# The mask product of the last attention: 128 rows in place of one, in an eight-core layer kernel

## The chip, the cores and the metric

The kernel runs on all 8 cores of one Trainium2 chip, four cores on each of its two dies. Every core works on its own share of the output. A run's time is the device time of the slowest core, in microseconds (us); the runs shown are executions of the same compiled program.

## The reference

The reference is one gated layer of four steps on `x` (8 sequences of 100 tokens, 256 wide) with a context of 361 tokens, 192 wide:

```python
x = x + tanh(g_xattn[0]) * cross_attention(layernorm(x), ctx)            # 8 heads of 64
x = x + tanh(g_ffn[0])   * recurrent_ffn(layernorm(x))                   # gated cell, 8 steps
x = x + tanh(g_xattn[1]) * perceiver_attention(ctx, layernorm(x), mask)  # 4 heads of 64
x = x + tanh(g_ffn[1])   * mixture_of_experts(layernorm(x))              # 32 experts, 4 chosen, 1 shared
```

The third step is the one that matters here. Its latents are the 100 tokens, its keys are the 361 context tokens and the 100 latents, and the mask hides context tokens:

```python
attn = einsum('bhid,bhjd->bhij', rmsnorm(q) * SCALE, rmsnorm(k))
full_mask = pad(mask, ((0, 0), (0, m)), constant_values=True)
attn = where(full_mask[:, None, None, :], attn, -finfo.max)
attn = softmax(attn, axis=-1)
```

## The kernel before

The recurrent cell makes the sequences depend on each other, so every core computes the first attention and the cell for all 8 sequences, one after the other, and then the third and fourth step for its own sequence alone. Products of the first attention and of the experts split each factor into a high and a low part of type fp32r (three products in place of one); the rest of TensorE's work is fp32. All waits are semaphores that are written out by hand, and each engine's order of work is the order of its code.

TensorE's part (`@block.tensor`) has four stretches. First come the pairs of heads of the first attention, `for p in range(HEADS0 // 2)`, with the projections, transposes and cell gates of other sequences laid between them by `around0`. Then the rest of that stage follows (`AFTER0`). Then comes the tail that this document is about, for the core's own sequence:

- `hx`, the last cell output, in bank 2: a product of `twos` and `bo_row`, both on one partition (L720), then the token part (L723) and the cell part (L736).
- `context_values(0)` and `(1)` (L731).
- `mask_to(2)` and `mask_to(3)`: for a head `h`, a bf16 product of `onesb` (1 x 100, all ones) and `maskb` (1 x 484) that puts the mask's row into all 100 rows of the bank of head `h` (L726). It opens the bank's sum (`start=True`); the scores are added to it later.
- The transposes of the normalised tokens `zN` (L747), after a wait for VectorE.
- `mask_to(0)` and `mask_to(1)`, which wait for `hx` to have left bank 2.
- Latent projections with `Wlat` (L761, L771, L761), scores of the four heads (L777), transposes of the probabilities (L798), their products with the values (L807), the output product (L816) and three products that keep TensorE at work (L705).
- The experts, in nine groups of four (L515 to L517, L857, L866), up to the end.

The mask itself is made early. SyncE loads it as bytes into `mask8` (L349), behind the other weights of the third step and ahead of the experts' first group (L318). GpSimd, at the sequence `b == 2`, sets `maskb`: the padding columns to -1e30, the 100 latent columns to 0, and the 361 context columns to `mask8 * 1e30 - 1e30`, so 0 where a token counts and -1e30 where it doesn't (L476 to L478). GpSimd also makes the first attention's `Wo` split (L454, L455) and the square roots of the norms (L388).

Of the kernel before, what the change touches and what calls it, by code (L numbers as in the profile page):

```python
# [6 lines left out]
S = 100  # L7
# [4 lines left out]
L = 361  # L12
# [9 lines left out]
NK1 = LP + S  # L22
# [57 lines left out]
def build(nc, x, consts_in, ctx, ctx_t, mask, rows, w0, wo0, wffn, wlat, wctx, wo1, wrt, wmoe, ident_in, out):  # L80
    F = mybir.dt.float32
    R = mybir.dt.float32r
    BF16 = mybir.dt.bfloat16
# [4 lines left out]
    with ExitStack() as stack, ExitStack() as early, ExitStack() as late:  # L88
        def sb(name, shape, dt=F, where=stack):
            return where.enter_context(nc.sbuf_tensor(name, shape, dt))  # L90
# [13 lines left out]
        nhalf = sb("nhalf", [128, 16])  # L104
        twos = sb("twos", [1, S])
        bo_row = sb("bo_row", [1, D])
        onesb = sb("onesb", [1, S], BF16)
        mask8 = sb("mask8", [1, L], mybir.dt.uint8)
        maskb = sb("maskb", [1, NK1], BF16)
        bob = sb("bob", [S, 2, D])  # L110


# [40 lines left out]
        def chunks(ap, k):  # L153
            return ap.rearrange("p (k n) -> p k n", k=k)
# [71 lines left out]
        def part(g, p):  # L226

            return w_raw[SLOT[g]][:, p * PART:(p + 1) * PART]
# [68 lines left out]
        SB1 = [bank[2], bank[3], bank[0], bank[1]]  # L297
# [8 lines left out]
        @block.sync  # L306
        def _(sp):
            def load_ct(b):
                s = b % 2
                if b >= 2:  # L310
                    sp.wait_ge(ct_split, b - 1)
                sp.dma_start(cT[:, s, :, :], chunks(ctx_t[b], KD)).then_inc(ld_ct[s], 16)

            def load_half(slot, g, i, done):
                sp.dma_start(slot[:, i * HALF:(i + 1) * HALF], w0[g, i]).then_inc(done[i], 16)

            def load_group(g):
                sp.dma_start(w_raw[SLOT[g]][:, :], wmoe[g, :, :]).then_inc(ld_we[g], 16)  # L318

            def load_down(g):  # L320
                sp.wait_ge(downd, g - 4)
                sp.dma_start(part(g, 2), wmoe[g, :, 2 * PART:3 * PART]).then_inc(ld_wd[g - 5], 16)

            sp.dma_start(X[:, 0:2, :], chunks(x[:, 0:2 * D], 2)).then_inc(ld_x, 16)
            sp.dma_start(ident[:, :], ident_in).then_inc(ld_x, 16)
            load_ct(0)
            load_half(raw_k, 0, 0, ld_wk)
            load_half(raw_q, 2, 0, ld_wq)
            for i in range(2):
                sp.dma_start(raw_v[:, i * HALF:(i + 1) * HALF], w0[1, i]).then_inc(ld_wv, 16)  # L330
            load_half(raw_k, 0, 1, ld_wk)
            load_half(raw_q, 2, 1, ld_wq)
            load_ct(1)
            sp.dma_start(consts[:, :], consts_in).then_inc(ld_small, 16)
            sp.dma_start(bob[:, 0, :], rows[0:D].partition_broadcast(S)).then_inc(ld_small, 16)
            sp.dma_start(bob[:, 1, :], rows[2 * D:3 * D].partition_broadcast(S)).then_inc(ld_small, 16)
            sp.dma_start(bo_row[:, :], rows[D:2 * D].partition_broadcast(1)).then_inc(ld_small, 16)
            sp.dma_start(X[:, 2:NB, :], chunks(x[:, 2 * D:NB * D], NB - 2)).then_inc(ld_xrest, 16)

            load_ct(2)  # L340
            sp.dma_start(WF[:, :, :, :], wffn.rearrange("p (g k n) -> p g k n", g=8, k=KD)).then_inc(ld_wf, 16)
            sp.wait_ge(k_split, 2)
            sp.dma_start(raw_k, wo0).then_inc(ld_wo, 16)
            sp.dma_start(ctok, chunks(ctx, LT)).then_inc(ld_ctok, 16)
            sp.dma_start(Wctx[:, :, :], chunks(wctx, KD)).then_inc(ld_l1, 16)
            sp.dma_start(Wlat[:, :, :], chunks(wlat, KD)).then_inc(ld_l1, 16)
            sp.dma_start(Wo1[:, :, :], chunks(wo1, KD)).then_inc(ld_l1, 16)
            sp.dma_start(Wrt[:, :, :], chunks(wrt, KD)).then_inc(ld_l1, 16)
            sp.dma_start(mask8[:, :], mask).then_inc(ld_mask, 16)  # L349

            sp.wait_ge(q_split, 2)
            sp.wait_ge(wv_split, 1)
            sp.wait_ge(wo_split, 1)
            load_group(0)
            for b in range(3, NB):
                load_ct(b)

            sp.wait_ge(j1, J1.done(("k", NB - 1, H0 // 2 - 1)))
            for g in range(1, 3):
                load_group(g)  # L360
            sp.wait_ge(j1, J1.done(("kt", LT - 1)))
            load_group(3)
            sp.wait_ge(vcd, LT)
            load_group(4)
            for g in range(5, NGROUPS):
                sp.wait_ge(w_low, 2 * (g - 5) + 2)
                sp.dma_start(w_raw[SLOT[g]][:, 0:2 * PART], wmoe[g, :, 0:2 * PART]).then_inc(ld_we[g], 16)
                if g >= 7:
                    load_down(g - 2)
            load_down(NGROUPS - 2)  # L370
            load_down(NGROUPS - 1)
            sp.wait_ge(summed, 1)
            sp.dma_start(out, Xo[:, :]).then_inc(stored, 16)
            sp.wait_ge(stored, 16)

        @block.gpsimd
        def _(pool):
# [11 lines left out]

            pool.memset(nhalf[:, :], -0.5).then_inc(init, 1)  # L390
            pool.memset(unit[:, :], 1.0).then_inc(init, 1)
            pool.memset(onesb[:, :], 1.0).then_inc(init, 1)
            pool.memset(twos[:, :], 2.0).then_inc(init, 1)

            def split_ct1():
# [105 lines left out]
        def _(pe):  # L501
# [221 lines left out]
                pe.matmul(hx, xT2o[:, k, :], WF[:, WO_, k, :], start=False, stop=False)  # L723

            def mask_to(h):
                pe.matmul(SB1[h][0:S, 0:NK1], onesb[:, :], maskb[:, :], start=True, stop=False)  # L726

            def context_values(i):
                dst = (bank[6], bank[6], bank[7])[i][:, i % 2 * I1:(i % 2 + 1) * I1]
# [9 lines left out]
            context_values(1)  # L739
            pe.wait_ge(mask_set, 3)  # L740
            mask_to(2)
            mask_to(3)

            def turn_to(dsts, src):
# [7 lines left out]
            turn_to(ZT, zN).then_inc(ztd, 1)  # L752
            pe.wait_ge(thd, 1)
            mask_to(0)
            mask_to(1)
            pe.wait_ge(zt_v, 1)
# [759 lines left out]
```

## Time and profile before

| | before |
|---|---|
| median of 3 runs | 292.86 us (291.94 to 293.08) |
| the profiled execution | 294.21 us |
| its slowest core (core 3) | span 291.4 us |
| its other cores | spans 285.1 to 289.6 us |
| TensorE busy, core 3 | 276.9 us, 95% of the span |
| VectorE, ScalarE, GpSimd busy | 62%, 50%, 19% |

The profile's spans are counted on each core from its first instruction to its last; the profiled execution is 2.8 us longer than the span of its slowest core. TensorE's granted clock stands beside each stretch as a share of full speed: 1.00 is 2.4 GHz, 0.50 is 1.2 GHz, and a value between them is a mean over both.

### The profile page before, as it was taken

The numbers are of one execution on the slowest core, as the hardware profiler recorded it, in microseconds if no ns is written. First come the engines' busy times: TensorE is split into PE (matmuls) and PEld (weight loads), VectorE is DVE, ScalarE is ACT, GpSimd is POOL, SyncE is SP. The second block draws the span as 40 slices with busy tenths as digits, with TensorE's granted clock in tenths as the row PEclk, the third lists the DMA queues.
The fourth block names the chain that finished last, engine by engine and source line by source line (L and its number), as shares of the span: only waits on it lengthen the run. The fifth ranks groups of instructions, "written<-read, shape, count | busy, mean of one in ns | idle before, by whom it ended". The sixth has DMA issues, their size and how long they took to land.

```text
span 291.4 us, 5515 instructions; the slowest of 8 cores (285.1 to 291.4 us)
## 1 busy us (share of the span) xinstructions
PE 276.9 (95%) x2078; PEld 219.1 (75%) x2078; DVE 181.8 (62%) x425; ACT 146.9 (50%) x374; POOL 56.6 (19%) x73
## 2 busy tenths in 40 slices
PE   6789989999999999999999999999899988999996
PEld 2457758879888888988988888878875655777774
DVE  1767697567776864777564664458644465976740
ACT  1564745554565465464556455466542252846430
POOL 0190611300170310122040040027340200000000
PEclk9999999999999999999999999999997799999999
DMA  5999561010001001000000000009350066293200
GB/s 122 263 241 311 208 255 67 2 51 2 0 12 41 4 0 53 0 2 1 2 2 1 1 2 2 0 0 329 124 201 0 0 234 273 71 315 120 72 0 14
DMA packets 5763, 24.78 MB, mean 85 GB/s; under 512 B 885, under 2 KB 1314, under 8 KB 4458
## 3 DMA queue, kind: packets, MB, share of 16 engines
q1 hardware_dynamic: 5738, 24.44, 25.6%
q8 instruction: 16, 0.26, 0.4%
q14 instruction: 9, 0.07, 0.1%
HBM read 24.34 MB, written 0.10 MB: 84 GB/s over the span
## 4 chain that ended last, share of the span: by engine, by line
PE 74%; DVE 10%; issue 6%; DMA 5%; ACT 3%; POOL 1%; POOLq 0%; SPq 0%; DVEq 0%
PE bank L515 11%; PE bank L516 8%; PE bank L517 8%; PE bank L539 6%; PE bank L591 6%; PE bank L589 5%; PE bank L866 5%; PE bank L556 5%; PE bank L526 5%; DMA w_raw<-in_wmoe 3%; DMA ident<-in_ident_in 2%; DVE v L1190 2%; PE bank L617 2%; PE bank L618 2%; PE bank L629 2%
## 5 line engine op out<-in xcount | busy, mean ns | idle before, releaser
L920 ACT ACTIVATE P<-bank,nmax 100x361 f32<-100x361 f32 x64 | 35.5, 560 | 43.5 <-DVE nmax L1162 43.5
L388 POOL TENSOR_TENSOR RS<-MV,nhalf 100x1 f32<-100x1 f32 x18 | 11.1, 619 | 164.0 <-DVE MV L1119 157.8
L1162 DVE TENSOR_REDUCE nmax<-bank 100x1 f32<-100x361 f32 x64 | 31.0, 526 | 4.4 <-PE bank L556 4.3
L1126 DVE TENSOR_TENSOR kT0L<-bank,kT0H 128x362 fp32r<-128x362 f32 x32 | 17.1, 534 | 20.5 <-ACT kT0H L900 20.4
L1239 DVE TENSOR_TENSOR wL<-w_raw,wH 128x1024 fp32r<-128x1024 f32 x18 | 21.9, 1246 | 11.4 <-ACT wH L900 8.6
L1168 DVE COPY PTs<-bank 128x300 f32<-128x300 f32 x32 | 14.9, 466 | 21.9 <-PE bank L526 20.7
L539 PE MATMUL bank<-PTs,v 128*64 128x100 f32 (+1 forms) x384 | 23.6, 257 | 2.2 <-DVE v L1190 1.1
L591 PE MATMUL bank<-cell,WF 128*128 128x100 f32 x168 | 25.6, 275 | 0.0
L539 PEld LDWEIGHTS bank<-PTs,v 128*64 128x64 f32 (+1 forms) x384 | 17.4, 136 | 10.8 <-issue 5.9
L589 PE MATMUL bank<-xT,WF 128*128 128x100 f32 x168 | 25.2, 273 | 0.2 <-DVE cell L1228 0.2
L589 PEld LDWEIGHTS bank<-xT,WF 128*128 128x128 f32 x168 | 23.0, 191 | 0.9 <-issue 0.4
L526 PE MATMUL bank<-ident,P 100*128 100x100 f32 x192 | 22.5, 251 | 0.3
L591 PEld LDWEIGHTS bank<-cell,WF 128*128 128x128 f32 x168 | 22.1, 192 | 0.0
L526 PEld LDWEIGHTS bank<-ident,P 100*128 100x128 f32 x192 | 18.8, 142 | 2.2 <-ACT P L920 1.2
L900 ACT ACTIVATE PTs<-bank 128x300 f32<-128x300 f32 (+1 forms) x42 | 18.6, 442 | 2.7 <-PE bank L857 2.7
L900 ACT ACTIVATE wH<-w_raw 128x1024 fp32r<-128x1024 f32 x18 | 18.4, 1058 | 0.8 <-DMA w_raw<-in_wmoe 0.8
L866 PE MATMUL bank<-w_raw,PTs 128*100 128x256 f32 x72 | 16.8, 379 | 0.0
L900 ACT ACTIVATE kT0H<-bank 128x362 fp32r<-128x362 f32 x32 | 15.0, 473 | 3.0 <-PE bank L618 3.0
L515 PE MATMUL bank<-wH,oTh 128*100 128x512 f32 x36 | 15.8, 440 | 0.7 <-DVE oTl L1398 0.7
L866 PEld LDWEIGHTS bank<-w_raw,PTs 128*100 128x100 f32 x72 | 11.8, 166 | 3.5
L515 PE MATMUL bank<-cTH,W0H 128*128 128x362 f32 x32 | 13.4, 418 | 1.1 <-DVE W0H L1138 1.1
L517 PE MATMUL bank<-wH,oTl 128*100 128x512 f32 x36 | 14.1, 393 | 0.0
(231 smaller groups left out, 649.6 us busy)
## 6 DMA issues: line engine op xcount, KB each, us to landing
w_raw<-in_wmoe SPq DMA_DIRECT2D x5, 1536.0 KB, 8.6
w_raw<-in_wmoe SPq DMA_DIRECT2D x4, 1024.0 KB, 8.7
cT<-in_ctx_t SPq DMA_DIRECT2D x8, 362.0 KB, 7.4
WF<-in_wffn SPq DMA_DIRECT2D x1, 2048.0 KB, 19.1
w_raw<-in_wmoe SPq DMA_DIRECT2D x4, 512.0 KB, 3.7
w_raw<-in_w SPq DMA_DIRECT2D x6, 256.0 KB, 7.8
Wlat<-in_wlat SPq DMA_DIRECT2D x1, 768.0 KB, 8.8
X<-in_x SPq DMA_DIRECT2D x1, 600.0 KB
```

The costliest lines, as they stand in the source:

```text
L515: pe.matmul(dst, w[0], v[0], start=start, stop=False)
L516: pe.matmul(dst, w[0], v[1], start=False, stop=False)
L517: return pe.matmul(dst, w[1], v[0], start=False, stop=stop)
L526: m = pe.transpose(bank[4 + g % 2][:, i * S:(i + 1) * S], P[:, g % 3, i * 128:(i + 1) * 128], ident[0:S, 0:S])
L539: m = pe.matmul(bank[7][e * DH:(e + 1) * DH, c * S:(c + 1) * S], v0[0:k, b % 2, i, h * DH:(h + 1) * DH], PTs[0:k, e, i * S:(i + 1) * S], s ...
L589: pe.matmul(part, WF[:, g, k, i * 128:(i + 1) * 128], xT2[:, b % 2, k, :], start=k == 0, stop=False)
L591: m = pe.matmul(part, WF[:, OVER_CELL + g, k, i * 128:(i + 1) * 128], cell2[:, b % 2, k, :], start=False, stop=k == KD - 1)
L866: m = pe.matmul(TOTAL[0:S, 0:D], PTs[:, g % 2, i * S:(i + 1) * S], w[:, i * D:(i + 1) * D], start=g == i == 0, stop=g == NGROUPS - 1 and i ...
L900: return act.activation(dst, src, ACT.Copy, scale=scale)
L920: act.activation(P[:, g % 3, 0:L], SBANK[g % AHEAD][0:S, 0:L], ACT.Exp, bias=nmax[:, g:g + 1], accum_out=esum[:, g:g + 1]).then_inc(expd, 1)
L1162: dve.tensor_reduce(nmax[:, g:g + 1], SBANK[g % AHEAD][0:S, 0:L], AX.X, ALU.max, negate=True).then_inc(maxed, 1)
L1239: dve.tensor_tensor(wL[n % HALVES][:, :, :], chunks(part(g, p), KD), wH[n % HALVES][:, :, :].bitcast(F), ALU.subtract).then_inc(w_low, 1)
```

## The change

The mask is loaded onto all 128 partitions, and `maskb` is made on all of them. The row of ones becomes a 128 x 100 matrix of 1/128, so the product sums 128 equal shares of the mask's row. It is still one matmul of 484 columns for each head, at the same four places. Instructions neither move nor change in number; one DMA and four GpSimd instructions cover 128 partitions in place of one.

```diff
-        onesb = sb("onesb", [1, S], BF16)
-        mask8 = sb("mask8", [1, L], mybir.dt.uint8)
-        maskb = sb("maskb", [1, NK1], BF16)
+        shareb = sb("shareb", [128, S], BF16)
+        mask8 = sb("mask8", [128, L], mybir.dt.uint8)
+        maskb = sb("maskb", [128, NK1], BF16)
...
-            sp.dma_start(mask8[:, :], mask).then_inc(ld_mask, 16)
+            sp.dma_start(mask8[:, :], mask[0].partition_broadcast(128)).then_inc(ld_mask, 16)
...
-            pool.memset(onesb[:, :], 1.0).then_inc(init, 1)
+            pool.memset(shareb[:, :], 1.0 / 128).then_inc(init, 1)
...
             def mask_to(h):
-                pe.matmul(SB1[h][0:S, 0:NK1], onesb[:, :], maskb[:, :], start=True, stop=False)
+                pe.matmul(SB1[h][0:S, 0:NK1], shareb[:, :], maskb[:, :], start=True, stop=False)
```

## Rows read from the trace of the kernel before

**Rows 1.** The page's slices, line of TensorE's granted clock (40 slices of 7.3 us).

```profile
PEclk9999999999999999999999999999997799999999
```

**Rows 2.** Windows from L720's start to the end: cores 0, 1, 3 to 7.

```profile
core 0: us, PE busy (x) PEld busy (x) DVE busy (x) ACT busy (x) POOL busy (x), PEclk, DMA share, GB/s
214.34:286.56 72.22, 66.94 (x355) 45.68 (x354) 42.48 (x105) 31.26 (x56) 3.14 (x4) 1.00 0.33 114
...
212.81:285.16 72.35, 66.92 (x355) 45.68 (x354) 42.49 (x105) 31.27 (x56) 3.13 (x4) 1.00 0.32 111
...
216.22:291.43 75.21, 70.06 (x355) 47.55 (x354) 42.58 (x105) 31.27 (x56) 3.14 (x4) 0.95 0.30 106
...
214.54:288.09 73.55, 68.52 (x355) 46.83 (x354) 42.58 (x105) 31.27 (x56) 3.14 (x4) 0.97 0.33 112
...
214.34:289.55 75.21, 70.09 (x355) 47.53 (x354) 42.57 (x105) 31.25 (x56) 3.13 (x4) 0.95 0.32 106
...
214.10:287.80 73.70, 68.57 (x355) 47.05 (x354) 42.59 (x105) 31.23 (x56) 3.14 (x4) 0.98 0.32 112
...
213.65:286.03 72.38, 66.98 (x355) 45.71 (x354) 42.48 (x105) 31.26 (x56) 3.13 (x4) 1.00 0.32 111
```

**Rows 3.** Timeline of TensorE on core 3: start us, us, instruction [idle before <- releaser].

```profile
216.22 0.67 PE L720 MATMUL bank<-bo_row,twos 1*100 1x256 f32 x2
...
221.40 0.61 PE L726 MATMUL bank<-maskb,onesb 1*100 1x484 bf16 x2
222.28 0.39 PE L747 MATMUL bank<-ident,zN 100*128 100x100 f32 x2 [0.28 <-DVE zN L1122]
222.60 0.94 PE L726 MATMUL bank<-maskb,onesb 1*100 1x484 bf16 x2
223.48 2.03 PE L761 MATMUL bank<-Wlat,zT 128*100 128x256 f32 x4
225.30 1.87 PE L771 MATMUL bank<-zT,Wlat 128*128 128x100 f32 x8
```

**Rows 4.** The same timeline on core 1.

```profile
219.84 1.08 PE L761 MATMUL bank<-Wlat,zT 128*100 128x256 f32 x4
220.76 1.03 PE L771 MATMUL bank<-zT,Wlat 128*128 128x100 f32 x8
```

**Rows 5.** Windows, same columns as rows 2: core 3 (three rows), core 5, core 4.

```profile
219.40:222.70 3.30, 3.02 (x12) 1.35 (x12) 2.09 (x7) 0.77 (x2) 0.56 (x1) 1.00 0.00 0
222.70:229.60 6.90, 6.90 (x22) 4.34 (x22) 1.67 (x5) 1.63 (x4) 1.01 (x1) 0.51 0.00 0
233.00:236.30 3.30, 2.81 (x21) 1.79 (x21) 2.79 (x9) 3.30 (x11) 0.00 (x0) 1.00 0.25 52
...
220.80:227.70 6.90, 6.90 (x22) 4.34 (x22) 1.65 (x5) 1.63 (x4) 1.01 (x1) 0.51 0.00 0
...
222.60:226.00 3.40, 3.40 (x15) 2.43 (x13) 1.01 (x3) 0.81 (x3) 1.01 (x1) 0.50 0.00 0
```

**Rows 6.** Groups of weight loads, core 3, 216 to 224 us: busy us, mean ns.

```profile
L723 PEld LDWEIGHTS bank<-WF,xT2o 128*100 128x100 f32 x4 | 0.6, 166 | 0.5 <-issue 0.4
...
L726 PEld LDWEIGHTS bank<-maskb,onesb 1*100 1x100 bf16 x4 | 0.3, 118 | 0.5 <-issue 0.3
```

**Rows 7.** Timeline of GpSimd on core 3.

```profile
38.77 1.40 POOL L388 TENSOR_TENSOR RS<-MV,nhalf 100x1 f32<-100x1 f32 x1 [2.49 <-DVE MV L1119]
...
83.25 0.79 POOL L424 TENSOR_SCALAR scratch<-xT,consts 128x200 f32<-128x200 f32 x1
...
85.18 1.22 POOL L478 TENSOR_SCALAR maskb<-mask 1x361 bf16<-1x361 uint8 x1
97.81 0.57 POOL L388 TENSOR_TENSOR RS<-MV,nhalf 100x1 f32<-100x1 f32 x1 [11.41 <-DVE MV L1119]
```

**Rows 8.** DMA issues, 22 to 48 us, core 3: KB each, us to landing.

```profile
Wo<-in_wo SPq DMA_DIRECT2D x1, 256.0 KB, 10.1
Wrt<-in_wrt SPq DMA_DIRECT2D x1, 32.0 KB, 11.8
```

## Prediction

> **What bounds the kernel now.** TensorE is busy for 95% of core 3's span, so first I looked at what sets its speed. The page's line of the granted clock is full in every slice but two, the 31st and 32nd, where it stands at 7 tenths [rows 1]. Those slices hold the tail after the recurrent cell. Second I took that tail core by core, in windows from the start of the instruction L720 to the end of the span [rows 2]. The work is the same on every core (355 matmul records), and no core waits for another. Cores 0, 1 and 7 need 72.22 to 72.38 us for it at a mean clock of 1.00 (core 2, not shown, lies between them). Cores 3 and 5 need 75.21 us at 0.95, core 4 needs 73.55 at 0.97, core 6 needs 73.70 at 0.98. So a fall of the clock costs 75.21 - 72.30 = 2.91 us where it is long and 73.55 - 72.30 = 1.25 to 73.70 - 72.30 = 1.40 us where it is short; it strikes four cores of eight here, the slowest among them.
>
> Third, the place. On core 3 the clock is at 0.51 from 222.70 to 229.60, on core 5 from 220.80 to 227.70, and on core 4 at 0.50 from 222.60 to 226.00 [rows 5]. Core 3's timeline shows what TensorE did before: a one-row product (L720), later two one-row mask products from 221.40, a gap of 0.28 us, two transposes, and two more mask products from 222.60, in which the clock falls [rows 3]. The products behind them pay: the first `Wlat` product takes 2.03 us on core 3 and 1.08 on core 1, where the clock held, the next one 1.87 against 1.03 [rows 3, 4].
>
> Fourth, why there. Plain busy time doesn't explain it. In the stretch ahead of the fall TensorE was busy 3.02 of 3.30 us; from 233.00 to 236.30, among the transposes of the probabilities, it was busy for less, 2.81 of 3.30, and the clock stayed at 1.00 [rows 5]. What sets the first stretch apart is that many of its columns go through the array with one row in use of 128, in the 1x484 records [rows 3]. My reading is therefore that the clock follows how much of the array works, and that the mask products count there as almost nothing. That the same code falls on some cores and not on others I take as a matter of where each core stands when the chip looks.
>
> **The change part by part.** *The clock.* All four mask products get 128 rows at unchanged places. By my reading the stretch then holds no one-row work but L720's two records, and the fall disappears on the cores that have it. That takes 2.91 us from core 3 (291.43 to 288.52), 2.91 from core 5 (289.55 to 286.64), 1.25 from core 4 (288.09 to 286.84) and 1.40 from core 6 (287.80 to 286.40), while cores 0 (286.56), 1 and 7 stay. Core 3 remains the last, since it starts L720 at 216.22 and core 1 at 212.81 [rows 2]. The bounds of this term on core 3 are 0 (the clock doesn't care for rows) and -2.91; I take -2.91, because the busier stretch fell and the less busy one didn't.
>
> A rule speaks against this. The Trainium skill, page "TensorE: Matmul & The Clock Gate", Part 1, describes a monitor that sets the clock by how busy TensorE has lately been, and its advice is to avoid pauses between bursts of matmuls; of how many rows a matmul uses it says nothing in this connection. By that rule the change gives nothing, and the profiled execution stays at 294.21 us; the pair of windows in rows 5 speaks against it.
>
> *The mask products themselves.* Each streams 484 columns before and after. Only the weight load could grow: 118 ns for 1x100 in bf16, 166 ns for 128x100 in fp32, the nearest row with 128 rows [rows 6]. Four loads of at most 0.05 us more make 0 to 0.2 us, most of it beside running matmuls. A gain isn't excluded either, but what could shrink is no more than the loads' own 4 x 0.118 = 0.5 us. I take 0, since the load has the same 100 columns and the same type.
>
> *GpSimd.* The instruction on the bytes goes from 1x361 (1.22 us) to 128x361. A 128x200 instruction takes 0.79 us, which is 3.9 ns an element of one partition, against 3.4 for the one-partition instruction [rows 7]; so partitions cost nothing here, and 128x361 at 3.9 ns is 1.43 us at most. What follows on GpSimd waits for VectorE after 11.41 us of idle time [rows 7], so 0.2 us more ends in that gap. If the cover were gone, it would cost those 0.2 us once. The three memsets stand in the same gap or ahead of the first load's landing. I take 0.
>
> *The DMA.* One packet of 361 bytes becomes 128 of them, behind `Wrt` and ahead of a wait of SyncE's for GpSimd. Nobody needs the mask itself before GpSimd's 85 us. What counts is what shares the DMA engines: the first attention's `Wo`, for which GpSimd waits. Nearest row: `Wrt`, 32 KB in small packets, took 11.8 us to land, where the 256 KB ahead of it took 10.1 [rows 8]. Small packets thus cost a landing up to 1.7 us more, and from below nothing. Behind `Wo`'s split GpSimd had 2.49 us idle ahead of its next square root at 38.77 [rows 7], so a delay of 1.7 ends there. I take 0.
>
> *Sum.* Against the profiled execution: 294.21 - 2.91 + 0 + 0 + 0 = 291.3 us (span 288.52 and the 2.78 us around it). The median of the runs, 292.86, is 1.35 below the profiled execution, so the median run's slowest core paid less. Two cases bound it. If that core was late like core 3 but had a short fall, it would stand at 288.52 + 1.3 + 2.78 = 292.6, near the median, and the change takes it to 291.3. If it was a core like 5 with a long fall, it stood at 289.55 + 2.78 = 292.3, and after the change the last is core 4, at 286.84 + 2.78 = 289.6. The median after lies between 289.6 and 291.3. I choose **290.6 us**, a little over the middle, because one core of eight was late in the execution that I can see.
>
> **The rivals.**
>
> *1. The clock goes by busy time, not by rows.* Then the falls stay where they are and only the small terms act: 292.9 us, the median of before. For it speaks that each core's fall stands around short waits (0.28 us ahead of the transposes [rows 3]) which the change keeps; the skill's rule above is this one. Against it stand the two windows of rows 5. 11 in 100.
>
> *2. The fall moves.* With the mask products counted, the emptiest stretch is a later one, between 233 and 243 us with its transposes and waits, and the clock falls just ahead of the dense expert products. A fall as short as core 4's, 3.40 us at 0.50, then costs half of itself, 1.7 us. On the core that sets the time this gives 290.6 + 1.7 = 292.3 us. Against it: the stretch from 233.00 to 236.30 kept 1.00 on core 3, and three more cores went through the whole tail without a fall [rows 2, 5]. 4 in 100.
>
> *3. Slower, through the mask's packets.* The 128 packets hold up the landing of `Wo`, GpSimd's split of it ends late, the square root at 38.77 follows late, VectorE stands behind that, and TensorE behind VectorE, on every core. It decides from a delay of 2.49 us on [rows 7]; each us above it is a us lost. To come out over 0.5% slower in spite of the gain it needs 2.49 + 2.3 + 1.46 = 6.3 us, where 2.3 is the gain forecast (292.86 - 290.6). As an outer bound, a whole landing of `Wrt` more (11.8 us [rows 8]) would cost 9.3 us: 299.9 us. For it: the mask's load is issued while `Wo` is still coming in. Against it: the nearest row gives 1.7 us. 3 in 100.
>
> That the change doesn't do what it says has no room: the same four products, with 128 rows, stand at the same places.
>
> **How the numbers follow.** My forecast, no fall of the clock in the tail on any core, has 82 in 100, and its own range is 289.4 to 292.0: 0.2 below the lower case of the sum, and 0.7 above the upper one for a core that comes later than core 3 or for the weight loads. 0.5% of 292.86 is 1.46 us, about what a measurement of this kernel can tell from no change: faster ends at 291.4. The forecast lies below that in some 83 of 100, since its upper case, 291.3, is close to the line. Faster: 0.82 x 0.83 = 0.68. Same: the other 0.14, rival 1 with 0.11 and rival 2 with 0.04, 0.29. Slower: rival 3, 0.03. The range reaches from 289.3 to 292.9, to take in rival 2 and the middle of rival 1; it leaves out rival 3, half of rival 1 and the forecast's own edges.
>
> **What would show it.** Right: in the profile after, the mean clock from L720 to the end is 1.00 on all eight cores, each tail lasts 72.2 to 72.5 us, the first `Wlat` product takes 1.1 us on every core, and the cores' spans then differ only by what they differed at L720's start. The mask products stand as 128*100 with unchanged time, GpSimd's instruction on the bytes takes under 1.5 us, and the square root near 38.8 us isn't late. Wrong: a core with a clock under 1.00 between the first mask product and the `Wlat` products (rival 1), or after 233 us (rival 2); or L720's start later on all cores by the same amount (rival 3). If all tails are 72.3 us and the median is still over 291.4, then the step from the profiled execution to the median was wrong: late cores, not falls, set the time.

## The result and the profile after

Over 18 runs each on the same chip, the median goes from 292.15 us to 291.05 us (289.60 to 292.34). The ratio is 0.9964, 95% interval [0.9948, 0.9980]. The gain of 1.10 us is 0.38%: the interval excludes no change, but the gain is less than the 0.5% that the prediction drew as its line for faster. 291.05 lies inside the range, 0.45 us above the 290.6 forecast; as a gain it is 1.10 us where 1.55 (from 292.15) to 2.3 (from 292.86) was forecast. The profiled execution went from 294.21 us to 290.97 us, for a reason that is only partly the change, as will be seen. A few executions of some kernels were slower as a whole, most of them with one die at a lower clock, and are left out of every median, count and ratio here.

The spans and mean granted clocks of the profiled execution after, all eight cores:

```profile
core 0: 284.9 us, clock 1.000
core 1: 287.6 us, clock 1.000
core 2: 288.4 us, clock 1.000
core 3: 286.2 us, clock 1.000
core 4: 286.8 us, clock 1.000
core 5: 285.5 us, clock 1.000
core 6: 285.6 us, clock 1.000
core 7: 289.0 us, clock 1.000
```

In this execution no core has a fall. The windows from L720's start to the end, core 0 (earliest), core 3 and core 7 (latest; columns as in [rows 2]):

```profile
212.66:284.87 72.21, 66.81 (x355) 45.69 (x354) 42.49 (x105) 31.26 (x56) 3.14 (x4) 1.00 0.31 111
...
213.73:286.16 72.43, 66.91 (x355) 45.71 (x354) 42.47 (x105) 31.26 (x56) 3.13 (x4) 1.00 0.31 111
...
216.61:289.03 72.42, 66.91 (x355) 45.72 (x354) 42.47 (x105) 31.27 (x56) 3.13 (x4) 1.00 0.32 111
```

All eight tails last 72.19 to 72.43 us at 1.00; core 3's was 75.21 at 0.95 [rows 2]. What is left between the cores is where they start: 212.66 to 216.61, a spread of 3.95 us, more than a long fall costs.

TensorE's timeline on core 7, at the place of [rows 3]:

```profile
221.78 0.61 PE L726 MATMUL bank<-maskb,shareb 128*100 128x484 bf16 x2
222.66 0.39 PE L747 MATMUL bank<-ident,zN 100*128 100x100 f32 x2 [0.28 <-DVE zN L1122]
222.89 0.57 PE L726 MATMUL bank<-maskb,shareb 128*100 128x484 bf16 x2
223.63 1.08 PE L761 MATMUL bank<-Wlat,zT 128*100 128x256 f32 x4 [0.16 <-DVE zT L1358]
224.55 1.03 PE L771 MATMUL bank<-zT,Wlat 128*128 128x100 f32 x8
```

And the two windows of core 7 that answer to [rows 5]:

```profile
219.80:223.10 3.30, 3.02 (x12) 1.41 (x12) 2.09 (x7) 0.76 (x3) 0.56 (x1) 1.00 0.00 0
223.10:230.00 6.90, 6.61 (x41) 4.31 (x40) 2.86 (x9) 2.08 (x6) 2.02 (x2) 1.00 0.00 0
```

The first is busy for the same 3.02 of 3.30 us as the stretch ahead of core 3's fall, the gap of 0.28 us included, and now the 6.90 us behind it run at 1.00 where core 3 had 0.51. The first two mask products take 0.61 us as before; the `Wlat` products take 1.08 and 1.03 us, where the fallen core had 2.03 and 1.87 [rows 3].

The small terms: the weight load of the mask products (core 7, groups by line), GpSimd's timeline on core 7, and the DMA issues of core 7 between 22 and 48 us:

```profile
L726 PEld LDWEIGHTS bank<-maskb,shareb 128*100 128x100 bf16 x4 | 0.4, 124 | 0.3 <-issue 0.3
```

```profile
39.19 1.40 POOL L388 TENSOR_TENSOR RS<-MV,nhalf 100x1 f32<-100x1 f32 x1 [2.49 <-DVE MV L1119]
...
85.57 1.21 POOL L478 TENSOR_SCALAR maskb<-mask 128x361 bf16<-128x361 uint8 x1
```

```profile
w_raw<-in_wo SPq DMA_DIRECT2D x1, 512.0 KB, 9.9
...
mask<-in_mask SPq DMA_DIRECT2D x1, 45.1 KB, 13.2
...
Wrt<-in_wrt SPq DMA_DIRECT2D x1, 32.0 KB, 13.4
```

Four weight loads grew by 6 ns each, 118 to 124 [rows 6]. GpSimd's instruction on the bytes takes 1.21 us on 128 partitions and took 1.22 on one [rows 7]. The first attention's `Wo`, for which GpSimd's split waits, is the row of 512 KB, loaded into `w_raw` (L343). It lands in 9.9 us on this core and in 7.0 to 10.8 us on the eight cores; before it took 6.9 to 11.6 us, and 9.6 on core 3. The row of 256 KB in [rows 8] has the same short name but is the output weight of the third step (L347). The square root behind the split still has 2.49 us of idle time ahead of it.

### The profile page after: what moved, and what is told of

The parts are those of the page before. It is cut to its first block, busy times and chain, and to the rows that moved or that the text cites. A ratio compares the mean times of both kernels' runs of the same rounds, so it can differ in the third digit from the quotient of the medians.

```text
span 289.0 us, 5515 instructions; the slowest of 8 cores (284.9 to 289.0 us)
## 1 busy us (share of the span) xinstructions
PE 274.0 (95%) x2078; PEld 217.4 (75%) x2078; DVE 182.1 (63%) x425; ACT 146.9 (51%) x374; POOL 56.6 (20%) x73
## 4 chain that ended last, share of the span: by engine, by line
PE 73%; DVE 10%; issue 6%; DMA 5%; ACT 3%; POOL 2%; POOLq 0%; SPq 0%; DVEq 0%
PE bank L515 11%; PE bank L516 8%; PE bank L517 8%; PE bank L539 6%; PE bank L591 6%; PE bank L589 5%; PE bank L866 5%; PE bank L556 5%; PE bank L526 5%; DMA w_raw<-in_wmoe 3%; DMA ident<-in_ident_in 2%; DVE v L1190 2%; PE bank L617 2%; PE bank L618 2%; PE bank L629 2%
## 5 line engine op out<-in xcount | busy, mean ns | idle before, releaser
L539 PEld LDWEIGHTS bank<-PTs,v 128*64 128x64 f32 (+1 forms) x384 | 17.4, 136 | 10.8 <-issue 5.9
```

What stands on the lines that cost most here:

```text
L539: m = pe.matmul(bank[7][e * DH:(e + 1) * DH, c * S:(c + 1) * S], v0[0:k, b % 2, i, h * DH:(h + 1) * DH], PTs[0:k, e, i * S:(i + 1) * S], s ...
```

## The experiments

The table counts, over the runs of each kernel, the core runs (one core in one run) whose mean granted clock was under 0.998. A fall of 3.4 us to half speed leaves 0.994 or less; shorter ones, seen in the last microsecond of some profiled cores (0.999), are not counted. The ratio is to the kernel before, on the same chip; the first line takes all runs of before that stand beside the experiments.

| kernel | core runs with a fall | slowest core had one | median us | ratio [95%] |
|---|---|---|---|---|
| before | 304 of 696 (44%) | 84 of 87 runs | 292.2 | |
| the change | 15 of 144 (10%) | 11 of 18 | 291.05 | 0.9964 [0.9948, 0.9980] |
| e1, load alone | 43 of 96 (45%) | 11 of 12 | 291.60 | 0.9993 [0.9964, 1.0022] |
| e2, 32 rows | 26 of 88 (30%) | 8 of 11 | 291.61 | 0.9992 [0.9962, 1.0022] |
| e3, one row, twice | 57 of 88 (65%) | 11 of 11 | 293.33 | 1.0051 [1.0015, 1.0087] |
| e4, mask loaded later | 9 of 96 (9%) | 8 of 12 | 290.61 | 0.9964 [0.9941, 0.9987] |
| e5, the change again | 9 of 96 (9%) | 5 of 12 | 290.82 | 0.9955 [0.9930, 0.9980] |
| e6, fill | 4 of 48 (8%) | 2 of 6 | 290.59 | 0.9937 [0.9912, 0.9962] |
| e7, quarters | 47 of 96 (49%) | 12 of 12 | 292.24 | 0.9998 [0.9978, 1.0018] |
| e8, fill and quarters | 30 of 88 (34%) | 10 of 11 | 291.43 | 0.9963 [0.9935, 0.9991] |
| e9, no copy | 14 of 88 (16%) | 8 of 11 | 291.65 | 0.9986 [0.9952, 1.0019] |
| e10, no copy, fill | 5 of 72 (7%) | 5 of 9 | 291.56 | 0.9958 [0.9929, 0.9986] |
| e11, no copy, fill, start | 1 of 48 (2%) | 1 of 6 | 290.94 | 0.9940 [0.9912, 0.9968] |
| e12, fill, start | 1 of 72 (1%) | 1 of 9 | 290.73 | 0.9933 [0.9909, 0.9958] |

**Rows or busy time: e1, e2, e3.** The theory is that the clock follows the rows in use, the rival that it follows busy time. e1 keeps the change's load and GpSimd work and gives the product back its single row:

```diff
-            pool.memset(shareb[:, :], 1.0 / 128).then_inc(init, 1)
+            pool.memset(shareb[:, :], 1.0).then_inc(init, 1)
-                pe.matmul(SB1[h][0:S, 0:NK1], shareb[:, :], maskb[:, :], start=True, stop=False)
+                pe.matmul(SB1[h][0:S, 0:NK1], shareb[0:1, :], maskb[0:1, :], start=True, stop=False)
```

> The mask is loaded and made on 128 partitions as in the change, but the product reads one row of it, as before. If the rows of the product are what holds the clock (my theory), four or so cores of eight have a tail of 73.5 to 75.2 us again, and the time is that of before within 0.3%. If the mask's 128 packets cost something of their own (rival: they delay the landing of Wo), it is slower than before by that price, 0.3 to 1 us. If the load or the GpSimd work were what helped, it would be about 1 us faster, like the change.

e2 is the same with `1.0 / 32` and `[0:32, :]`.

> The change with 32 rows of 1/32 in place of 128 of 1/128. If the clock follows how much of the array works, a product of 32 rows counts for a quarter: some cores still fall, fewer than the half of before, perhaps one or two of eight, and the time lies between before and the change (0.3 to 0.8 us under before). If any product that isn't a single row is enough, it equals the change. If rows don't count at all, it equals before.

e3 starts from the kernel before and doubles the one-row product, so that TensorE is busier:

```diff
-                pe.matmul(SB1[h][0:S, 0:NK1], onesb[:, :], maskb[:, :], start=True, stop=False)
+                for n in range(2):
+                    pe.matmul(SB1[h][0:S, 0:NK1], onesb[:, :], maskb[:, :], start=n == 0, stop=False)
```

> Before, with each one-row mask product issued twice into the same sum (the mask then counts -2e30 in place of -1e30): TensorE is busier, but no more rows work. By the rival that the clock goes by busy time, the falls vanish and the tail is 72.3 + 0.8 us on all cores, so the time is 0.3 to 1 us under before. By my theory the stretch with little of the array at work grows longer: at least as many cores fall as before, the tail is 0.8 us longer, and the time is 0.8 to 1.5 us over before.

Measured: e1 is back at the falls (45%) and the time of before. e2 lies between in falls (30%), and its time can't be told from before. e3 has more falls than before (65%) and is slower. e1's core 0, windows and timeline of TensorE:

```profile
213.98:289.07 75.09, 70.10 (x355) 47.59 (x354) 42.56 (x105) 31.23 (x56) 3.13 (x4) 0.95 0.31 110
...
220.60:227.40 6.80, 6.80 (x22) 4.27 (x20) 1.74 (x5) 1.49 (x4) 1.01 (x1) 0.50 0.00 0
```

```profile
220.35 0.86 PE L726 MATMUL bank<-maskb,shareb 1*100 1x484 bf16 x2
221.14 2.03 PE L761 MATMUL bank<-Wlat,zT 128*100 128x256 f32 x4
```

e3's core 1, windows and timeline:

```profile
217.30:220.60 3.30, 3.30 (x14) 1.63 (x14) 2.09 (x7) 0.70 (x3) 0.56 (x1) 1.00 0.00 0
...
220.70:227.50 6.80, 6.80 (x22) 4.39 (x22) 1.33 (x4) 1.18 (x4) 1.01 (x1) 0.50 0.00 0
```

```profile
219.19 1.01 PE L727 MATMUL bank<-maskb,onesb 1*100 1x484 bf16 x4
...
220.46 1.61 PE L727 MATMUL bank<-maskb,onesb 1*100 1x484 bf16 x4
222.00 2.03 PE L762 MATMUL bank<-Wlat,zT 128*100 128x256 f32 x4
```

The profiles also show the place. The clock fell in or right behind the mask products on 12 of 24 profiled cores with one row (before, e1, e3), on 2 of 8 with 32 rows (e2), and on none of 80 with 128 rows (the change, e4 to e12).

The e3 rows settle it. TensorE is busy for all of the 3.30 us ahead, and the clock still goes to 0.50: half speed, with `Wlat` at 2.03 us again. In the change the same stretch is busy 3.02 of 3.30 and keeps 1.00. The rule of the Trainium skill that rival 1 stood for (page "TensorE: Matmul & The Clock Gate", Part 1) speaks of busy time alone; these windows differ from it, and the measurement decides.

**The load of the mask: e4**, with the load of the 128 packets moved behind the first group of the experts' weights:

```diff
-            sp.dma_start(mask8[:, :], mask[0].partition_broadcast(128)).then_inc(ld_mask, 16)
             ...
             load_group(0)
+            sp.dma_start(mask8[:, :], mask[0].partition_broadcast(128)).then_inc(ld_mask, 16)
```

> The change, with the mask's load issued behind the experts' first group, so that its 128 packets no longer share the engines with Wo. If they cost nothing, as I predicted, it equals the change within 0.2%. If they delay Wo's landing and with it VectorE on some cores, it is 0.3 to 1 us faster than the change.

Measured: 0.9964, the change's own ratio. The cores without a fall have a mean span of 286.44 us in e4 and 286.42 in the change. The packets cost nothing that can be measured.

**The falls that stay: e5, e6.** About one core run in ten still falls. e5 is the change, run again to find where.

> The change once more, as it is, beside the next three on the same chip. By my theory about a tenth of the core runs still show a clock under 1.00, and the profile shows where: at the start of the program, or in the tail behind the latent projections. Ratio to before 0.995 to 0.998. If those are rival 2 (falls moved), they stand between 233 and 243 us on the slowest core, or 14 to 27 us behind L720's start.

Two places appear in the profiles of e4 and e5. The first is the start of the program on cores whose data come late. e5's core 0, timeline of TensorE and window:

```profile
4.33 5.94 PE L678 MATMUL bank<-P 100*100 100x512 f32 x8
10.67 0.54 PE L604 MATMUL bank<-ident,XN 100*128 100x100 f32 x4 [0.40 <-DVE XN L1122]
12.26 0.47 PE L515 MATMUL bank<-cTH,W0H 128*128 128x362 f32 x1 [1.05 <-DVE W0H L1138]
```

```profile
12.40:15.80 3.40, 3.40 (x15) 3.40 (x16) 1.45 (x3) 1.42 (x2) 0.33 (x1) 0.51 0.95 222
```

Waits and transposes come first, and then the clock falls under the first key projection, which came at 12.26 us here. All four profiled cores that fell at the start (one each in e4, e5, e6, e8) had it at 12.2 us or later, but three as late (e4's core 5, e7's cores 3 and 5) kept the clock. The second place is the transposes of the probabilities. Windows of e4's core 1:

```profile
229.90:233.40 3.50, 2.90 (x21) 1.84 (x21) 2.95 (x10) 3.50 (x11) 0.00 (x0) 1.00 0.24 53
233.40:236.90 3.50, 3.50 (x33) 2.57 (x34) 0.76 (x2) 0.44 (x2) 0.00 (x0) 0.51 0.96 337
```

That is rival 2's place and length: the stretch of transposes and waits, then 3.50 us at 0.51. The tail of 73.7 us puts its cost at 1.3 us, where the rival reckoned 1.7. It stood on one profiled core of e4 and one of e7.

e6 puts three mask products, read by nobody, between those transposes:

```diff
             for h in range(H1):
+                if h < 3:
+                    pe.matmul(bank[6][0:S, 0:NK1], shareb[:, :], maskb[:, :], start=True, stop=True)
                 pe.wait_ge(expd1, h + 1)
```

> The change, with one more 128-row product of 484 columns ahead of the transposes of the first three heads' probabilities, into a bank that is free there (its result isn't read). If the falls that are left stand in that stretch, they get rarer: under 6 core runs in 100 in place of 10, and the time is 0.2 to 0.5 us under the change. If they stand at the start of the program, the count stays near 10 in 100 and the time is that of the change or up to 0.4 us over it, for the added products.

Measured: 0.9937, falls in 8% of core runs against the change's 10%, too few runs to tell these apart. No profiled core with the fill (40) fell in that stretch, but only two of 40 without it did, so it is not shown that the fill removes these falls.

**Late cores: e7 to e11.** The tails now are alike, so what makes a core late lies earlier. One cause is the start: in the change's profile the first key projection begins at 9.15 us on core 0 and at 12.09 on core 7. Another shows on VectorE. GpSimd's and VectorE's timelines of the change's core 2, where the span is 288.4 us:

```profile
32.56 1.89 POOL L454 TENSOR_TENSOR Wo0H<-w_raw,unit 128x1024 fp32r<-128x1024 f32 x1 [2.01 <-DMA w_raw<-in_wo]
34.53 2.37 POOL L455 TENSOR_TENSOR Wo0L<-w_raw,Wo0H 128x1024 fp32r<-128x1024 f32 x1
...
34.54 2.65 DVE L1174 COPY spare<-esum 100x512 f32<-100x512 f32 x1
```

That copy takes 0.43 us in its other places. Here it starts 0.01 us behind the second instruction of GpSimd's split of `Wo` and ends 0.29 us behind it; on each of the eight cores it ends about 0.3 us behind the split. In the change's profile four cores have it at 1.57 to 2.65 us (1, 2, 4, 7), and they take 204.4 to 205.2 us from the first key projection to L720; the other four, with 0.62 to 0.65 us (a short wait too, not the undisturbed copy for which e7's expectation takes it), take 202.8 to 203.5. The same four cores are the ones on which the split had to wait for `Wo` to land (0.91 to 2.01 us, above for core 2), so the stretch goes back to a late landing. That the stretch makes the core late is a correlation so far, and e7 and e9 were to test it. e7 cuts GpSimd's two instructions into quarters, so that the copy has less to wait for:

```diff
-            own_result(pool.tensor_tensor(halves[0], wide, unit[:, 0:1].broadcast_to(list(wide.shape)), ALU.mult))
-            pool.tensor_tensor(halves[1], wide, halves[0].bitcast(F), ALU.subtract).then_inc(wo_split, 1)
+            quarters = [slice(i * 256, (i + 1) * 256) for i in range(4)]
+            for q in quarters:
+                own_result(pool.tensor_tensor(halves[0][:, q], wide[:, q], unit[:, 0:1].broadcast_to([128, 256]), ALU.mult))
+            for q in quarters:
+                m = pool.tensor_tensor(halves[1][:, q], wide[:, q], halves[0][:, q].bitcast(F), ALU.subtract)
+            m.then_inc(wo_split, 1)
```

> The change, with GpSimd's two instructions for the split of Wo cut into quarters. Theory: the cores are late at L720's start because VectorE's copy of the inverse sums (0.63 us where it is alone) stands up to 2.65 us while GpSimd's long instruction runs; with quarters it ends by 0.6 us later at most, the late cores gain 0.5 to 2 us and the time is 0.3 to 1 us under the change. If the lateness comes from the first loads alone, or if VectorE waits for the whole row of quarters, the time is that of the change.

e8 is e7 with e6's fill.

> The change with the fill products and the quarters together. By my theory the two gains add, 0.5 to 1.5 us under the change, a ratio to before of 0.990 to 0.995; if neither place matters, the ratio is that of the change.

Both missed. The copy is short again (0.43 to 0.89 us), but e7's time is that of before and e8's only that of the change. e7's core 2, timelines of GpSimd, VectorE and TensorE, and the window behind:

```profile
33.03 2.94 POOL L456 TENSOR_TENSOR Wo0H<-w_raw,unit 128x256 fp32r<-128x256 f32 x4 [3.32 <-DMA w_raw<-in_wo]
36.05 3.68 POOL L458 TENSOR_TENSOR Wo0L<-w_raw,Wo0H 128x256 fp32r<-128x256 f32 x4
39.69 0.55 POOL L388 TENSOR_TENSOR RS<-MV,nhalf 100x1 f32<-100x1 f32 x1
...
40.27 0.41 DVE L1126 TENSOR_SCALAR XN<-X,MV,RS 100x256 f32<-100x256 f32 x1 [2.51 <-POOL RS L388]
...
42.20 1.27 PE L543 MATMUL bank<-PTs,v 128*64 128x100 f32 x12 [3.29 <-DVE v L1194]
```

```profile
40.80:47.60 6.80, 5.41 (x32) 5.09 (x33) 4.54 (x11) 3.13 (x8) 0.00 (x0) 0.50 0.76 278
```

The split now takes 6.7 us (33.03 to 39.73) where the change's core 2 needs 4.3 (32.56 to 36.90). The square root follows without the idle time that used to stand ahead of it, VectorE waits 2.51 us, TensorE 3.29, and the clock is at 0.50 from 40.8 to 47.6 us. It is rival 3's chain, step by step, released by a longer split and not by the mask's packets. Three profiled cores of e7 fell there (1, 2 and 6), the three whose split had waited longest for `Wo` (2.53 to 3.50 us).

e9 puts a product with ones in the place of the copy:

```diff
-                dve.tensor_copy(inverse[:, :].rearrange("p (h d) -> p h d", d=DH),
-                                esum[:, g0:g0 + H0].unsqueeze(2).broadcast_to([S, H0, DH])).then_inc(recd, 1)
+                if b == 0:
+                    dve.wait_ge(init, 4)
+                dve.tensor_tensor(inverse[:, :].rearrange("p (h d) -> p h d", d=DH),
+                                  esum[:, g0:g0 + H0].unsqueeze(2).broadcast_to([S, H0, DH]),
+                                  unit[0:S, 0:1].unsqueeze(2).broadcast_to([S, H0, DH]), ALU.mult).then_inc(recd, 1)
```

> The change, with VectorE's copy of the inverse sums written as a product with 1.0 (a TENSOR_TENSOR, which in the traces so far never stretched beside GpSimd's split of Wo). Theory: the copy's stretch of up to 2.65 us is what makes single cores late at 33 to 37 us; the product takes 0.6 to 0.7 us on every core, the cores whose copy was stretched gain 0.5 to 2 us, and the time is 0.3 to 1 us under the change. Rival: it stretches like the copy, or the late cores are late from the first loads alone; then the time is that of the change.

e10 is e9 with e6's fill.

> The same with the three fill products ahead of the transposes of the probabilities: no fall of the clock behind L720's start on any core, some at the start of the program left; 0.1 to 0.4 us under the run without the fill.

e11 adds a product, read by nobody, to the program's start:

```diff
+                if key == BEFORE0[0]:
+                    pe.matmul(bank[3][0:S, 0:256], P[:, 0, 0:S], P[:, 1, 0:256], start=True, stop=True)
```

> The same with one more product of 256 columns in the gap of about 1 us ahead of the first key projection. By my theory the falls at 12 to 13 us that are left on late cores go, the count of core runs with a clock under 1.00 drops below 4 in 100, and the time is 0.1 to 0.5 us under the run without it. If the added product delays the early cores and the falls stay, it is up to 0.4 us slower.

The theory that only a copy stretches is refuted. VectorE's timeline of e9's core 7:

```profile
34.30 2.54 DVE L1176 TENSOR_TENSOR spare<-esum,unit 100x512 f32<-100x512 f32 x1
```

The product stretches as well, and takes 0.69 us in the other sequences, where the copy took 0.43. The cores without a fall are 0.6 us longer (287.02 against 286.42). e10 and e11 carry the same product: falls are 7% and 2%, and their times can't be told from e9's or from the change's.

**e12** leaves out what e9 brought and keeps the change, e6's fill and e11's product at the start.

> The change with the three fill products in the tail and the one at the start, and VectorE's copy as it was. By my theory the falls that the change leaves (about a tenth of the core runs) drop under 4 in 100, as in the run with the product in place of the copy, and nothing is added elsewhere: a ratio to before of 0.990 to 0.994, the best of these kernels. If the falls that are left cost nothing, because other late cores set the time, the ratio is the change's, 0.995 to 0.998.

Measured: falls in 1 of 72 core runs, 290.73 us, ratio 0.9933 [0.9909, 0.9958]. Its ratio is the lowest here, but the interval overlaps that of the change, so a lead over it is not shown. Falls are rarer than in the change (15 of 144); which of the two additions does that isn't told apart. With almost no fall left the slowest core's span still averages 288.4 us, 1.8 above the mean core: what is left there is lateness. e12's core 5, timeline of TensorE at the start, with the added product third:

```profile
2.51 7.66 PE L678 MATMUL bank<-P 100*100 100x512 f32 x10 [2.51 <-DVE P L1136]
10.00 0.51 PE L604 MATMUL bank<-ident,XN 100*128 100x100 f32 x4
10.35 0.60 PE L685 MATMUL bank<-P 100*100 100x256 f32 x2
10.59 0.52 PE L515 MATMUL bank<-cTH,W0H 128*128 128x362 f32 x1
```

## Why the prediction was right in its mechanism and too large in its size

**The clock term, right.** The falls at the mask products are gone on all profiled cores, and e1 to e3 show that it is the rows: the same places and the same columns with one row bring them back, more columns of one row make them more frequent, and 32 rows stand between. That a core falls in some runs and not in others stays unexplained; "where each core stands when the chip looks" was not tested.

The pair of windows in [rows 5] was weaker evidence than it was taken for: e4's core 1 fell behind the same later stretch, busy for 2.90 of 3.50 us.

**The small terms: right in size, one of them for a wrong reason.** Mask products: 4 x 6 ns, against 0 to 0.2 us. GpSimd: 1.21 us, under the 1.43 estimated. DMA: no delay of `Wo` shows, and e4 shows that no cost is left. But the 2.49 us of idle time that was to take up a delay [rows 7] is no cover. Core 3 before, timelines of GpSimd and VectorE:

```profile
33.89 2.40 POOL L455 TENSOR_TENSOR Wo0L<-w_raw,Wo0H 128x1024 fp32r<-128x1024 f32 x1
...
35.19 1.38 DVE L1174 COPY spare<-esum 100x512 f32<-100x512 f32 x1
...
38.48 0.15 DVE L1119 TENSOR_SCALAR MV<-MV 100x1 f32<-100x1 f32 x1
```

The split ends at 36.29 us, VectorE's copy at 36.57, and from there VectorE works without a pause up to `MV`, for which the square root at 38.77 waits. On core 0 the split ends at 34.44 us and the square root starts at 36.92, again 2.5 us later. So on such a core a later split moves the square root and VectorE with it, from the first us of delay on. That nothing was lost is owed to the landing of `Wo`, which shows no delay, and not to the idle time; here the prediction had luck.

**Rival 1** is refuted by e3. **Rival 2** got a small part: the clock did fall in its place on two profiled cores. It is one of the two places where the remaining falls were seen. **Rival 3** did not happen here. Its chain is as described, since e7 set it off; its condition, a delay above the 2.49 us, fails with the cover.

**The step from the profiled execution to the median failed.** The two cases that were to bound it both took a whole fall from the slowest core and let nothing but falls and one late core stand behind it. The gain came out at 1.10 us, and its parts say why. Falls: the slowest core had one in 84 of 87 runs of before, long (a mean clock under 0.99) in 44 of them; after the change it still had one in 11 of 18, of which one was long. Lateness: in the other 7 runs the slowest core had none and was slowest all the same. The mean over all cores' spans falls by 0.8 us (287.5 to 286.7) and that over the slowest cores by 1.0 (290.1 to 289.1), much less than the 2.91 us of a long fall. In the profile after, the last core is 7, which starts L720 3.95 us behind core 0 and loses nothing in the tail. I had taken the starts of one execution as the kernel's own ("one core of eight was late"); core 3, late at 216.22 before [rows 2], starts at 213.73 after. So the sum against the profiled execution, 291.3 for 290.97 measured, was also met partly by chance: it assumed core 3 would stay last.

By its own words the prediction names this outcome: all tails at 72.3 us with a median near the 291.4 line means that late cores set the time. The median stayed under that line, by 0.35 us, and the 292.15 measured for before beside it put the gain on the "same" side.

In the profile after, of the 3.95 us by which core 7 starts L720 behind core 0, 2.94 are there at the first key projection and 1.01 come after it. What stays open is why some cores get their data later, and how much of the 1.01 us the stretched copy costs: no run here removed the stretch without adding something else.

## What to carry to other kernels

A product with one row in use, ahead of dense work, can halve the clock of what follows even where TensorE never pauses; filling the 128 rows with equal shares of the same row costs nothing measurable here. But a fall that shows on four cores of a profile is worth its length to the median only if no other core is nearly as late, so compare where the cores start the stage before booking it. Idle time ahead of an instruction takes up a delay only if what ends it doesn't itself hang on the delayed work. So before booking it, or cutting a long instruction into pieces, follow the wait back to its start.

## What the runs showed of the hardware

- **Rows in use count for the granted clock.** With TensorE busy for all of 3.30 us, about 1 us of it with one row in use, the clock went to 0.50 (e3); busy 3.02 of 3.30 with 128 rows in that place, it stayed at 1.00 (the change). Core runs with a fall: 44 to 45% with one row, 30% with 32, 9 to 10% with 128 (the change, e4, e5).
- **Some VectorE instructions stand still beside a long GpSimd instruction.** The copy of 100x512 took 2.65 us against 0.43, until 0.29 us behind the end of GpSimd's instruction; a product with two operands in SBUF (the on-chip memory) stretched the same way (2.54 us). The Trainium skill, page "SBUF — State Buffer", section "SBUF: two separate sides", describes a pair of SBUF ports that VectorE and GpSimd share: the instruction that starts first holds it to its end, and one of the other engine that needs it waits. It counts VectorE instructions with two SBUF inputs among these. Both rows agree with it.
- **GpSimd's time does not grow with partitions** for the instruction on the bytes: 1.22 us on one, 1.21 on 128.
- **Smaller GpSimd instructions cost more in sum:** the split of `Wo` took 5.8 to 6.7 us in eight pieces (e7's cores 0 and 2) against 4.3 in two. How much of this is a fixed cost of each piece isn't told apart.
